# Four attention-and-mixture layers on one core: zero fill from device memory, bias loads on GpSimd's queue, and a new order of copies and routing steps in the 32-head attention

## The edit

The zero fill now reads from a strip of zeros in device memory (16 x 264 floats), written once in the setup stage. All sixteen transfers are issued in the linear stage, each with pieces of 16.9 KB from device memory to device memory. The bias transfers are issued by GpSimd, in order with its other work: the copies to `bias_rows` stand after its memsets, and GpSimd waits for them before the last two root steps. In the 32-head attention ScalarE's copies move back among the exponentials; expert choice and placement move to the end of VectorE's iterations, the counting matmuls to the end of TensorE's iteration, and the scatters one iteration later.

```diff
+    def write_zeros(eng):
+        of_block = slots_in.rearrange("(b p t) d -> b p (t d)", p=P, t=NB)
+        strip = io["zeros"].rearrange("(a n) -> a n", a=1).broadcast_to([P, NB * W])
+        for e in range(NE):
+            eng.dma_start(of_block[e], strip).then_inc(zeroed, 16)
 # setup, SyncE
-                write_zeros(sp, 0, 2)
+                sp.dma_start(io["zeros"].rearrange("(a n) -> a n", a=NB // 2), flat(xs_wide[0:NB // 2])
+                             ).then_inc(strip_ready, 16)
 # linear, SyncE
-                write_zeros(sp, 2, 7)
+                sp.wait_ge(strip_ready, 16)
+                write_zeros(sp)
 # masked attention, SyncE
-                sp.dma_start(bias_raw, io["l2_gub"]).then_inc(b_in, 16)
-                for i in range(3):
-                    sp.wait_ge(b_parted, i + 1)
-                    sp.dma_start(bias_rows[i]..., bias_part[i]).then_inc(b_out, 16)
-                sp.wait_ge(b_out, 48)
-                sp.wait_ge(b_parted, 7)
-                sp.dma_start(gbias[0:3], bias_rows).then_inc(b_back, 16)
-                write_zeros(sp, 7, 10)
-                sp.wait_ge(b_back, 16)
 # masked attention, GpSimd
+                pool.dma_start(bias_raw, io["l2_gub"]).then_inc(b_in, 16)
                 pool.wait_ge(b_in, 16)
 ...
                 pool.wait_ge(b_parted, 6)
-                pool.sem_inc(b_parted, 1)
+                for i in range(3):
+                    pool.dma_start(bias_rows[i]..., bias_part[i]).then_inc(b_out, 16)
+                pool.wait_ge(b_out, 48)
+                pool.dma_start(gbias[0:3], bias_rows).then_inc(b_back, 16)
                 root(pool, 8)
                 root(pool, 9)
+                pool.wait_ge(b_back, 16)
 # first mixture, SyncE
-                if layer == 1:
-                    write_zeros(sp, 10, ZEROS)
 # 32 heads, GpSimd
-            scatter_in = {count_in + 2: 2, count_in + 3: 4, count_in + 4: 4, count_in + 5: 4}
+            scatter_in = {count_in + 3: 4, count_in + 4: 4, count_in + 5: 4, count_in + 6: 2}
 # 32 heads, TensorE
                     if there(b - 3):
-                        count_and_route(b)
+                        route_logits(b)
                     if there(b + 3):
                         project(b + 3)
+                    count(b)
 # 32 heads, ScalarE
-                        if n == 0 and there(b - 1):
+                        if n == 2 and there(b - 1):
                             copy_sums(b - 1)
-                        if n == 4 and (there(b + 3) or there(b - 3)):
+                        if n == 6 and (there(b + 3) or there(b - 3)):
                             copy_x(b)
-                        if n == 6 and (there(b + 1) or there(b - 3)):
+                        if n == 7 and (there(b + 1) or there(b - 3)):
                             copy_v(b)
 # 32 heads, VectorE: the four route(b) inside an iteration are gone
+                    if b == count_in:
+                        some(choice, None)          # before norms(b)
 ...
+                    if b == count_in - 1:
+                        some(choice, 3)             # after moments
+                    if b > count_in:
+                        some(placement, {1: 2, 2: 3}.get(b - count_in, 1))
```

More of the change, by code:

```diff
@@ L188, in _build @@
     zeroed = top.enter_context(nc.semaphore("zeroed"))
+    strip_ready = top.enter_context(nc.semaphore("strip_ready"))
     kv_done, kv_copied = (top.enter_context(nc.semaphore(n)) for n in ("kv_done", "kv_copied"))
     kv_stored = [top.enter_context(nc.semaphore(f"kv_stored{i}")) for i in range(5)]
[L192 to L196, removed]
+    def write_zeros(eng):
[3 more added lines that the diff above has]
+            eng.dma_start(of_block[e], strip).then_inc(zeroed, 16)
     MOE = {1: dict(E=20, I=176, parts=2, k=4, E_I=704), 2: dict(E=18, I=128, parts=1, k=2, E_I=256),
@@ L603, in _ @@
             def _(sp):
-                sp.dma_start(bias_raw, io["l2_gub"]).then_inc(b_in, 16)
-                for i in range(3):
-                    sp.wait_ge(b_parted, i + 1)
-                    sp.dma_start(bias_rows[i].rearrange("(p j) -> p j", j=NE * 2), bias_part[i]).then_inc(b_out, 16)
-                sp.wait_ge(b_out, 48)
-                sp.wait_ge(b_parted, 7)
-                sp.dma_start(gbias[0:3], bias_rows).then_inc(b_back, 16)
-                write_zeros(sp, 7, 10)
-                sp.wait_ge(b_back, 16)
                 for home in (3, 4):
@@ L629, in _ @@
                 pool.wait_ge(b_parted, 6)
-                pool.sem_inc(b_parted, 1)
+                for i in range(3):
+                    pool.dma_start(bias_rows[i].rearrange("(p j) -> p j", j=NE * 2), bias_part[i]).then_inc(b_out, 16)
+                pool.wait_ge(b_out, 48)
+                pool.dma_start(gbias[0:3], bias_rows).then_inc(b_back, 16)
                 root(pool, 8)
                 root(pool, 9)
+                pool.wait_ge(b_back, 16)
             @block.tensor
@@ L778, in many_heads @@
              lg_ready, v_ready, s_ready, e_ready, pv_done, pvT_ready, turned_back, i_ready, o_ready, added, own,
-             pool_own, tri_ready, sel_ready, cnt_copied, placed, route_own, mask_ready, row_added, var_ready, rstd_ready, mean_ready, l_ready, r_normed, cleared) = (
+             pool_own, tri_ready, sel_ready, cnt_copied, placed, route_own, mask_ready, row_added, var_ready, rstd_ready, mean_ready, l_ready, r_normed, cleared, counted) = (
                 sem(n) for n in ("normed", "turned", "xT", "p", "sq", "sum", "root", "scaled", "qkt", "q", "k", "lg",
@@ L782, in many_heads @@
                                  "cntc", "placed", "rown", "mk", "rowadd",
-                                 "var", "rstd", "mean", "lready", "rnormed", "clr"))
+                                 "var", "rstd", "mean", "lready", "rnormed", "clr", "counted"))
             ready = [sem(f"ready{u}") for u in range(2)]
@@ L987, in turn_x, with count @@
                     last.then_inc(turned, 1)
-                def count_and_route(b):
-                    pe.wait_ge(xT_ready, b + 4)
+                def count(b):
                     if b == count_in:
+                        pe.wait_ge(l_ready, b - 2)
                         chosen = rt["sel"][:, 0:MIDDLE]
@@ L997, in count_and_route, with route_logits @@
                         nc.tensor.matmul(T[:, D + NE + n_counts:D + NE + 2 * n_counts].rearrange(
-                            "p (e t) -> p e t", e=NE), ones[:], chosen.rearrange("p t e -> p e t"), start=True, stop=True)
+                            "p (e t) -> p e t", e=NE), ones[:], chosen.rearrange("p t e -> p e t"), start=True, stop=True
+                            ).then_inc(counted, 1)
+                def route_logits(b):
+                    pe.wait_ge(xT_ready, b + 4)
                     for c in range(C):
@@ L1195, in placing @@
                 def placing():
-                    dve.wait_ge(l_ready, count_in - 2)
+                    dve.wait_ge(counted, 1)
                     nc.vector.tensor_copy(counts, T[:, D + NE:D + NE + 2 * n_counts]).then_inc(cnt_copied, 1)
+                    yield
                     yield from place_tokens(2, dve, route_step, rt, 0, MIDDLE, (cnt_copied, 1),
@@ L1203, in _, with some @@
                 choice, placement = choosing(), placing()
[L1205 to L1209, removed]
+                def some(steps, n):
+                    for _ in itertools.islice(steps, n):
+                        pass
                 def norms(b):
@@ L1220, in _ @@
                     if b == count_in + 1:
-                        route(b)
+                        next(placement)
                     if there(b + 2):
@@ L1252, in _ @@
                         finish(b - 1)
-                    route(b)
+                    if b == count_in:
+                        some(choice, None)
                     if b >= -1:
@@ L1264, in _ @@
                         moments(sides, b + 1)
+                    if b == count_in - 1:
+                        some(choice, 3)
+                    if b > count_in:
+                        some(placement, {1: 2, 2: 3}.get(b - count_in, 1))
+                some(placement, None)
     def channel_heads(rt, scattered):
@@ L2775 @@
     io["slots_out"] = nc.dram_tensor("slots_out", [ROUTED * P, D], F32, kind="Internal").ap()
+    io["zeros"] = nc.dram_tensor("zeros", [NB * W], F32, kind="Internal").ap()
     io["kv"] = nc.dram_tensor("kv", [P, NB, 2 * D], F32, kind="Internal").ap()
```

## The computation

```python
# 32 heads of 8 features, RMS-normed queries and keys (L2_xattn)
# x += tanh(g_xattn[2]) * softmax(q k^T / sqrt(8)) v
aff = jax.nn.sigmoid(jnp.einsum('bsd,de->bse', x, wa))       # router of L2_ffn, 16 experts
topk_p, topk_i = jax.lax.top_k(aff, K)                       # K = 2
y = gelu(einsum('bsd,edf->bsef', x, g) + gb) * (einsum('bsd,edf->bsef', x, w1) + b1)
routed = sum over the chosen experts of p * (y @ w2 + b2)
```

## Baseline

| what | value |
|---|---|
| time, median of 3 runs (lowest to highest) | 1251.71 us (1251.55 to 1255.08) |
| profiled execution: its time, its span | 1251.58 us, 1249.8 us |
| TensorE matmul busy | 1067.5 us (85%) |
| VectorE, GpSimd, ScalarE busy | 748.4, 605.6, 498.2 us |
| 32-head attention: first exponential to last | 524.8 to 660.6 us |
| its exponentials, 128 of 128x512 | 71.5 us, 605 ns each |
| granted clock from 93 to 155 us | 0.83, then 0.79 |

### Profiler output for the unedited kernel

How to read it: one execution, slowest core, us unless ns; L and a number is a source line. 1 busy time by engine, 2 the same in 40 slices (tenths; PEclk the granted TensorE clock), 3 DMA queues, 4 the chain that set the end, 5 groups by cost and what they waited for, 6 DMA issues and landing times. The chain is left out here.

```text
span 1249.8 us, 25495 instructions
## 1 busy us (share of the span) xinstructions
PE 1067.5 (85%) x7158; PEld 784.2 (63%) x7159; DVE 748.4 (60%) x2777; ACT 498.2 (40%) x1341; POOL 605.6 (48%) x945
## 2 busy tenths in 40 slices
PE   4986799999999998699997989948887867799970
PEld 4564588887777775366555778825554536688850
DVE  6775645224444443788864555567777876555548
ACT  0055322213333332377663234405664542254430
POOL 5652105771333334666562535545564676455550
PEclk9998789999999999799998999957998988899995
DMA  9897981222333333422511145440000622466648
GB/s 401 259 336 232 344 278 66 104 109 74 108 105 110 105 109 106 154 84 86 211 56 42 70 121 154 127 152 2 2 2 1 269 95 90 128 162 167 162 125 317
DMA packets 96045, 175.74 MB, mean 141 GB/s; under 512 B 11518, under 2 KB 71166, under 8 KB 94846
## 3 DMA queue, kind: packets, MB, share of 16 engines
q1 hardware_dynamic: 74841, 117.85, 30.5%
q0 software_dynamic: 17664, 48.91, 10.7%
q10 hardware_dynamic: 3456, 7.93, 1.7%
HBM read 85.89 MB, written 88.76 MB: 140 GB/s over the span
## 5 line engine op out<-in xcount | busy, mean ns | idle before, releaser
L2338 PE MATMUL bank<-weights,xT 128*128 x832 | 240.8, 412 | 0.2 <-ACT xT L2434 0.2
L2161 POOL DMA_INDIRECT slots_out<-weights,y_rows x128 | 122.8, 959 | 114.7 <-DVE y_rows L2605 68.9
L2155 POOL DMA_INDIRECT slots_in<-xn_wide,row_in x110 | 106.6, 969 | 123.4 <-ACT rows L2410 61.7
L2338 PEld LDWEIGHTS bank<-weights,xT 128*128 128x128 f32 x832 | 142.9, 192 | 24.3 <-issue 0.7
L2161 POOL DMA_INDIRECT slots_out<-pack,y_rows x80 | 76.5, 956 | 137.2 <-DVE y_rows L2605 133.5
L2434 ACT COPY xT<-bank 128x256 f32<-128x256 f32 x208 | 77.4, 372 | 114.9 <-PE bank L2330 114.7
L2249 PE MATMUL bank<-xT,weights 128*128 128x256 f32 x416 | 106.8, 403 | 2.3 <-ACT xT L2398 2.3
L1570 PE MATMUL bank<-ctx,weights 32*128 32x256 f32 x512 | 80.0, 459 | 31.6 <-DVE weights L1726 25.8
L1643 ACT ACTIVATE weights<-bank 128x512 f32<-128x512 f32 x128 | 72.6, 596 | 63.4 <-PE bank L1578 63.4
L1726 DVE TENSOR_REDUCE weights<-bank 128x2 f32<-128x512 f32 x128 | 85.8, 682 | 16.7 <-PE bank L1570 16.2
L2249 PEld LDWEIGHTS bank<-xT,weights 128*128 128x128 f32 x416 | 81.6, 201 | 17.7 <-ACT xT L2398 4.1
(11 more groups left out here) (436 smaller groups left out, 2452.3 us busy)
## 6 DMA issues: line engine op xcount, KB each, us to landing
slots_in<-xs_wide SPq DMA_DIRECT2D x16, 2112.0 KB, 19.3
weights<-slots_in SPq DMA_DIRECT2D x96, 132.0 KB, 2.4
xs_wide<-slots_in SPq DMA_DIRECT2D x72, 132.0 KB, 2.2
weights<-slots_out SPq DMA_DIRECT2D x17, 512.0 KB, 9.4
rows<-slots_out SPq DMA_DIRECT2D x16, 512.0 KB, 3.5
weights<-in_l_gu SPq DMA_DIRECT2D x1, 7040.0 KB
pack<-slots_in SPq DMA_DIRECT2D x40, 132.0 KB, 2.2
weights<-in_l_gu SPq DMA_DIRECT2D x1, 4352.0 KB, 13.5
```

The lines of the kernel that those rows point to most:

```text
L2155: pool.indirect_dma_start(out=slots_in, in_=xn_wide[:, t, :], in_offset=None, out_offset=bass.IndirectOffsetOnAxis(ap=row_in[:, t, i:i + 1 ...
L2161: pool.indirect_dma_start(out=slots_out, in_=y[:, n % U, :], in_offset=None, out_offset=bass.IndirectOffsetOnAxis(ap=y_rows[:, n % U:n % U ...
L2338: last = nc.tensor.matmul(out, xT[:, n.c % 2, c, :], flat(gu_w[:, ds(e, 1), c, :]), start=(c == 0), stop=(c == C - 1 and layer != 2))
```

## Expected

SyncE's zero-transfer issues were taken to bound the linear stage's end, TensorE's order the 32-head attention. Sum: 1251.7 - 6 + 2 + 3 - 1 - 2 = about 1247.7; predicted 1247.5 us, range 1238 to 1257.

## On the chip

The edit cost 2.8% of the run time.

The changed kernel takes 1286.86 us (median of 9 runs, 1285.11 to 1289.59); the kernel before takes 1252.42 us in the 10 runs beside them. The ratio is 1.0276, 95% interval 1.0257 to 1.0295. The profiled execution has a span of 1285.9 us against 1249.8 us, so the two traces can be laid side by side for the missing 36.1 us.

A forecast was written before the change was run, and what follows sets the result against it.

The forecast's parts named there:

- with few, long pieces SyncE should be through early: End of the linear stage: SyncE's zero-transfer issues finish early, so the boundary shrinks to about 1.2 us, about 5 us gained.
- The strongest way to end slower: Masked attention: bias trips take 12.6 us or more, stage ends some 9 us late, attention's loss stays; about 1257 us.
- the 2 us that the sum set aside: Masked attention: three bias trips in a row on GpSimd, 8 to 10 us each, lose 2 us at the stage's end.
- 0.25 us lost in each of some twelve iterations: 32-head attention: later copies of the sums and x move the logits from 605.85 to 606.1 us; 3 us lost.
- The last iterations give back 1: 32-head attention: the last iterations, without projection, give back 1 us of the 3 us lost.
- the new places should save 2: 32-head attention: three iterations with routing steps run 3.2 us over the others; moving the steps saves 2 us.
- About 5 us gained: Boundary after the linear stage: the wait for SyncE shrinks to about 1.2 us, about 5 us gained.
- The further 1 us: Boundary after the linear stage: TensorE, not idle that long, keeps its full clock, 1 us more gained.

## Afterwards

### Why the prediction was wrong

The forecast was 1247.5 us, range 1238 to 1257; the kernel takes 1286.9.

**Main cause, and the step that failed: "with few, long pieces SyncE should be through early".** The forecast saw that the engines leave each stage together and that SyncE's issues of zero transfers held the linear stage's end (busy until 103.31 us, ScalarE's last copy at 97.02), and then took the hold to come from the number of pieces. It gave no time to the fact that the change moves all sixteen transfers into this one stage, where there were five. The traces show issues that are held until earlier transfers have drained. In the changed kernel the first nine issues take 0.6 to 0.7 us each, the tenth 2.9, the last six 54 us together: some nine transfers of 2.1 MB can be under way, and the others wait for the DMA engines, which need about 8.5 us for one (2.16 MB at the 250 to 260 GB/s of the trace). SyncE was held until 135.77 us, all engines stood still for 37 us, and the linear stage grew from 31.6 to 63.6 us: 32.0 of the 36.1 us by which the traces differ. With the same sixteen transfers issued 8, 4 and 4 in three stages, the next stage began at 99.04 us, and the kernel took 1260.5 us. With the zero fill alone put back as it was, it took 1248.7 us, and the whole loss was gone. With the fill back on the chip's zero tile in short pieces, but all sixteen in the linear stage, only two to three transfers fitted, the pause was 66 us and the kernel took 1312.4. The long pieces do what the forecast expected of them (nine transfers ahead instead of two), and that is not enough for sixteen.

The bill could have been written from the trace of the kernel before: between 72 and 99 us the DMA engines were busy all the time at about 340 GB/s, so by that rate sixteen transfers of 2.16 MB need 34.6 MB / 340 GB/s = 102 us, in a stage with 25 us of work. They took 141 us, from the first issue at 72.9 us to the last landing at about 214 us. Only the depth of the queue was unknown, and it would have had to hold twelve transfers to hide them.

**The strongest way to end slower was the wrong one.** It named the bias chain, in which GpSimd loads the gate biases, sends them to device memory and reads them back, each waiting for the one before: three trips of 12.6 us each, 9 us lost. The three trips took 8.7, 9.7 and 7.8 us, at or just under the 8 to 10 that the forecast expected, and the last of them was issued at 163.67 us, 26.7 us after the first. The masked attention took 36.7 us against 36.2: of the 2 us that the sum set aside, the stage shows 0.5. The mechanism itself is real. In a run whose zeros were read in short pieces from device memory the trips took 17.7, 17.1 and 12.5 us, and the stage 57.1 us. It was the length of the trips that the rival had wrong.

**What the long transfers cost beside the pause.** The first mixture took 5.4 us longer: two 256 KB stores of ScalarE's queue landed after 14.9 to 22.2 us, not 6.5, and TensorE stood idle for 8.36 us, before 0.75. With the zero fill put back the mixture took 356.0 us, as before. The Trainium skill, "DMA: Bandwidth & Descriptors", section "Queues, rings and completion order", says that each DMA engine takes turns between the queues a packet at a time. No run here shows the turns. What fits them is that a store beside 16.9 KB pieces, of which one takes 965 ns of an engine, lands after about three times as long as one beside pieces of 1056 bytes and 51 ns from the chip's tile. What speaks against the length of the pieces as the cause is that with short pieces from device memory, of 45 ns each, the stores were late too (19.9 us). The cause stays open. The forecast had no term for this.

**"0.25 us lost in each of some twelve iterations".** This missed: the middle iterations took 8.63 us, before 8.64. All times that follow are from the start of an iteration's scores, which TensorE makes in two halves. The forecast had the copy of the sums 0.4 us later, and it came 0.25 us later (from 2.36 to 2.61 us). It let the second half of the scores end 0.3 us earlier, and it ended 0.6 us earlier (4.99 us, before 5.60). And the copy of x began at 6.46 us, where the forecast had 6.78, and the router's logits behind it at 7.12 us, where the forecast had 7.38 and the kernel before 7.13. Gain and loss cancel.

**"The last iterations give back 1", "the new places should save 2".** The signs held. The last three iterations gave 2.6 us, and they took as long with ScalarE's order alone changed, so this is the order's doing. The three iterations with routing steps gave 2.2 us, and nothing with the order alone, so this comes from the steps' new places. The first two gave 0.3 us, which the sum did not have. The stage as a whole gained 4.6 us, and the attention's change alone makes the kernel 1246.7 us, ratio 0.9955 (0.9933 to 0.9977).

**"About 5 us gained" at the boundary** did not come in the changed kernel, yet the run with the transfers spread over three stages shows it: there ScalarE's pause ahead of the next stage shrank from 6.8 us to 0.8 us, and the linear stage took 26.3 us, before 31.6. The further 1 us, for a TensorE that keeps its clock, is not to be seen: the masked attention took 37.5 us there, before 36.2. The forecast's idea of the boundary was right, and putting all sixteen transfers in front of it was what undid it.

### What to carry to other kernels

An issue of a DMA is free only while the queue has room: where a barrier stands behind it, add up the bytes issued ahead of that barrier, divide by the rate that the profile shows, and compare with the work of the stage. Moving transfers to another stage is a change of its own beside a change of their shape, and was the larger one here. The shape had its price too: with the long pieces from device memory spread over three stages the kernel still took 1260.5 us, where 1246.7 us came with the fill left as it was. And a chain of small dependent transfers that is priced as the risk may hide behind the stage's work (26 us of trips in a stage of 36.7), while a bulk transfer on another queue, which seems to run in the background, may hold every engine.

### What the runs showed of the hardware

- With pieces of 16.9 KB some nine transfers of 2.1 MB could be under way on SyncE's queue before an issue waited; with pieces of 1056 bytes from the chip two to three. The waiting issue took 7.1 to 12.5 us in the first case and 6.0 to 7.3 us in the second, about the time in which one transfer drained.
- Zeros from a tile on the chip went out at 343 GB/s in pieces of 1056 bytes. From a 16.9 KB strip in device memory, read whole by each piece, 260 GB/s in the longer pieces. From one row of 1056 bytes in device memory, read again by every piece, 70 GB/s, with the DMA engines busy for 0.22 of the time. What limits the last was not tried; a row of its own for each piece would tell more.
- A quiet core is seen in the granted clock: 0.51 over the 37 us in which no engine computed, which is the lower of TensorE's two levels, 1.2 GHz.
